# Four moves in the slot schedule of an attention block: an MLP product, a mean and a variance, a key product read by VectorE, a second launch

**Trace summary.** The page is one execution under the profiler, slowest core; times in us unless marked ns, Lnnn a source line. Parts: engine busy times, 40 slices in busy tenths (PEclk is TensorE's granted clock), DMA queues, the critical chain, the costliest instruction groups (busy, mean ns, idle before and its releaser), DMA issues.

```text
span 2287.6 us, 32502 instructions
## 1 busy us (share of the span) xinstructions
PE 2166.3 (95%) x12240; PEld 732.6 (32%) x12240; DVE 1715.4 (75%) x1516; ACT 1533.9 (67%) x2619; POOL 1843.4 (81%) x552
## 2 busy tenths in 40 slices
PE   6788999999999999999999999999999999998988
PEld 3322333333333333323333333333333333332222
DVE  6777777777777777777777777777777777776745
ACT  3466776767677676766767677676766767666663
POOL 3578979989897998979889897998989799787820
PEclk8799999999999999999999999999999999999999
DMA  4101112111111211111121111211111120111100
GB/s 107 32 22 45 38 38 65 47 55 30 38 56 47 65 42 45 44 38 56 47 64 30 43 42 47 65 47 51 34 38 56 47 65 20 46 47 37 56 1 37
DMA packets 66009, 104.64 MB, mean 46 GB/s; under 512 B 23872, under 2 KB 24640, under 8 KB 65856
## 3 DMA queue, kind: packets, MB, share of 16 engines
q1 hardware_dynamic: 65856, 102.57, 15.9%
HBM read 35.14 MB, written 16.78 MB: 23 GB/s over the span
## 4 chain that ended last, share of the span: by engine, by line
PE 75%; ACT 10%; DVE 10%; issue 4%; POOL 1%; SPq 0%; DMA 0%; ACTq 0%; DVEq 0%; POOLq 0%
PE scores_pv L842 34%; PE aux_ps L842 32%; PE scores_q L842 9%; DVE maxima L689 6%; ACT expo L594 4%; ACT pair_sum L513 1%; ACT hidden L599 1%; DVE x L670 1%; ACT L639 1%; ACT L599 1%; DVE z L661 1%; POOL exp_sum L379 1%; ACT hidden L506 1%; DVE y L718 1%; DVE attended L713 0%
## 5 line engine op out<-in xcount | busy, mean ns | idle before, releaser
L594 ACT ACTIVATE expo<-scores_pv 128x512 f32<-128x512 f32 x2048 | 1150.3, 597 | 510.9 <-PE scores_pv L842 498.3
L689 DVE TENSOR_REDUCE maxima<-scores_q 128x3 f32<-128x1536 f32 (+1 forms) x677 | 1180.4, 1744 | 335.7 <-PE scores_q L842 332.8
L379 POOL TENSOR_TENSOR exp_sum<-exp_sum,expo 128x2048 f32<-128x2048 f32 x294 | 1332.5, 4532 | 39.1 <-ACT expo L594 1.7
L842 PE MATMUL scores_pv<-q_stack,k_stack 97*128 97x512 f16 x2048 | 701.4, 385 | 41.0 <-ACT expo L594 33.0
L842 PE MATMUL scores_pv<-expo,v_tok 128*32 128x512 f32 x4096 | 547.0, 606 | 0.0
L379 POOL TENSOR_TENSOR exp_sum<-expo 128x2048 f32<-128x2048 f32 x62 | 281.2, 4536 | 250.8 <-PE aux_ps L842 238.1
L842 PEld LDWEIGHTS scores_pv<-q_stack,k_stack 97*128 97x128 f16 x2048 | 186.3, 97 | 662.2 <-ACT expo L594 491.6
L842 PE MATMUL scores_q<-k_hi,q_hi 32*128 32x512 f16 x2015 | 266.6, 386 | 42.4 <-DVE maxima L689 40.7
L842 PEld LDWEIGHTS scores_q<-k_hi,q_hi 32*128 32x128 f16 x2015 | 68.6, 91 | 392.1 <-issue 351.5
L842 PE MATMUL aux_ps<-pair_sum,mean_ones 128*128 128x256 f32 x496 | 144.2, 398 | 16.7 <-DVE x L670 7.1
L842 PE MATMUL aux_ps<-attended,wo 128*128 128x512 f32 x256 | 133.2, 605 | 2.2 <-DVE attended L713 2.2
(11 more groups left out here) (105 smaller groups left out, 1869.0 us busy)
## 6 DMA issues: line engine op xcount, KB each, us to landing
x<-in_x_dram SPq DMA_DIRECT2D x16, 1024.0 KB, 5.0
q_stack<-q_hi SPq DMA_DIRECT2D x256, 64.0 KB, 2.0
k_stack<-k_hi SPq DMA_DIRECT2D x256, 64.0 KB, 2.0
y<-in_x_dram SPq DMA_DIRECT2D x15, 1024.0 KB, 5.0
out_dram<-y SPq DMA_DIRECT2D x30, 512.0 KB, 2.8
k_stack<-k_lo SPq DMA_DIRECT2D x128, 64.0 KB, 2.0
q_stack<-q_lo SPq DMA_DIRECT2D x128, 64.0 KB, 2.0
x<-in_x_dram SPq DMA_DIRECT2D x2, 512.0 KB, 4.2
```

Of the source, the lines that this page charges most:

```text
L379: add(exp_sum[:], first, expo[:, t % RING], ALU.add).then_inc(tiles_added, 1)
L594: nc.scalar.activation(expo[:, s % RING, j, :], scores_t[:, (COL_TILES * s + j) % BANKS_T, :], ACT.Exp, scale=SCALE).then_inc(exp_ready, 1)
L689: nc.vector.tensor_reduce(maxima[:, of[0]:of[-1] + 1], banks[:, 0:len(of), :], AX.X, ALU.max).then_inc(max_ready, 1)
L842: return nc.tensor.matmul(dst, lhs, rhs, start=start, stop=stop, skip_group_check=True)
```

**Old kernel.**

- median of 3 runs: 2295.06 us (2293.22 to 2295.22)
- profiled execution: 2289.65 us, span 2287.6 us
- TensorE (PE) busy: 2166.3 us, 95%
- GpSimd (POOL) busy: 1843.4 us, 81%
- VectorE (DVE) busy: 1715.4 us, 75%
- ScalarE (ACT) busy: 1533.9 us, 67%
- granted TensorE clock, mean: 0.986

**Reference program.**

```python
B, C, H, W = x.shape                                  # 16, 256, 32, 32
x_tok = jnp.transpose(x.reshape(B, C, H * W), (0, 2, 1))
res = layernorm(x_tok, norm_w, norm_b)
q = jnp.einsum('bsc,hcd->bshd', res, Q_W) + Q_b       # k and v the same way
scale = 1.0 / jnp.sqrt(jnp.float32(C))
qk = jnp.einsum('bshd,bthd->bhst', q, k) * scale
attn = jax.nn.softmax(qk, axis=-1)
o = jnp.einsum('bhst,bthd->bshd', attn, v)
o = jnp.einsum('bshd,hdc->bsc', o, O_W) + O_b
o = o + x_tok
m = layernorm(o, ln2_w, ln2_b)
m = jax.nn.gelu(m @ W1.T + b1, approximate=False) @ W2.T + b2
out = m + o
```

**Patch.** Five edits. `W2_2`, a quarter of the MLP's second product, moves from slot 30 to slot 29, and `NM0` is then the first task of slot 30, so that it stands ahead of the last score tile. In slot 10 `MEAN2_0` comes ahead of `VAR1_0`, which exchanges their PSUM banks and the order in which TensorE makes them. `QK5` (K's third product) gets its high half from VectorE and not from ScalarE, as `QK3` and `QK4` do. The second launch of slot 24 moves to slot 25. And where a slot with two launches follows another one (slot 8, after slot 7), all of its split task now comes ahead of the second launch.

```diff
--- before.py
+++ after.py
@@ -40,18 +40,18 @@
 
 SCHEDULE = {
     0: ["V0"], 1: ["SUM3"], 2: ["V1"], 3: ["MEAN1_0", "MEAN1_1"], 4: ["O0"], 5: ["O1"], 6: ["O2"], 7: ["V2"],
-    8: ["O3"], 9: ["SUM0"], 10: ["VAR1_0", "MEAN2_0"], 11: ["MEAN2_1", "VAR1_1"], 12: ["V3"], 13: ["QK0", "NM1"], 14: ["QK1"],
+    8: ["O3"], 9: ["SUM0"], 10: ["MEAN2_0", "VAR1_0"], 11: ["MEAN2_1", "VAR1_1"], 12: ["V3"], 13: ["QK0", "NM1"], 14: ["QK1"],
     15: ["QK2"], 16: ["VAR2_0"], 17: ["SUM1"], 18: ["VAR2_1"], 19: ["W1_0"], 20: ["W1_1"], 21: ["W1_2"],
     22: ["W1_3"], 23: ["QK3", "QK4"], 24: ["QK5", "QK6"], 25: ["SUM2"], 26: ["W2_0"], 27: ["QK7"], 28: ["W2_1"],
-    30: ["W2_2", "NM0"], 31: ["W2_3"],
+    29: ["W2_2"], 30: ["NM0"], 31: ["W2_3"],
 }
 
-TWO_LAUNCHES = (0, 2, 5, 7, 8, 13, 18, 21, 24, 27, 29)
-FIRST_TWO_LAUNCHES = (0, 2, 4, 5, 7, 8, 9, 10, 13, 18, 21, 24, 27, 29)
+TWO_LAUNCHES = (0, 2, 5, 7, 8, 13, 18, 21, 25, 27, 29)
+FIRST_TWO_LAUNCHES = (0, 2, 4, 5, 7, 8, 9, 10, 13, 18, 21, 25, 27, 29)
 SECOND_AT_END = set(TWO_LAUNCHES)
 
 AFTER_EXP = {11: ["z_hi0"], 13: ["z_hi1"], 5: ["square1_0"], 6: ["square1_1"], 12: ["square2_0"], 14: ["square2_1"]}
-READ_AFTER = {"QK5": 2, "QK6": 3}
+READ_AFTER = {"QK6": 3}
 PAIR_SUMS = {0: [("mean", 1, 0), ("mean", 1, 1)],
              8: [("square", 1, 0), ("square", 1, 1), ("mean", 2, 0), ("mean", 2, 1)],
              12: [("square", 2, 0)], 16: [("square", 2, 1)]}
@@ -59,7 +59,7 @@
 NORMALISE_FIRST = {11}
 Z_LO = {11: 0, 12: 1}
 GELU = {23}
-DVE_HI = {3, 4}
+DVE_HI = {3, 4, 5}
 JOINS = {13: 1, 30: 0}
 
 TAIL = ["SUM3", "O0", "O1", "O2", "MEAN2_0", "O3", "MEAN2_1", "VAR2_0", "VAR2_1"] + [
@@ -1044,6 +1044,9 @@
                     if has(b, "attend"):
                         scores_for_exp(b, s, 3)
                     if s in SECOND_AT_END:
+                        if after_two:
+                            for _ in split:
+                                pass
                         for n, i in launches[1:]:
                             scores_for_max(n, n % 2, i)
                     for _ in split:
```

**Outcome.** The kernel needs nearly the same time, 0.18% more.

| | before | changed |
|---|---|---|
| median | 2294.7 us | 2298.14 us |
| range | 2289.75 to 2296.49 us | 2296.02 to 2301.89 us |
| profiled execution | 2289.65 us | 2297.3 us |

The ratio is 1.0018, with a 95% interval of 1.0011 to 1.0025: the changed kernel is slower by a little.

A forecast was written before the change was run, and what follows sets the result against it. TensorE was taken to bound the kernel almost everywhere, so only its waits could be won: 0.4 + 0.3 + 0.5 = 1.2 us an image, over about 14 images 17 us, so 2279 us, range 2264 to 2296.

The forecast's parts named there:

- the step that it priced at zero: Slots 24 and 25: the second launch's move and QK5's high half on VectorE, counted as nothing for both together.
- the three terms with a price: Gains an image: 0.4 us in slots 8 and 9, 0.3 in slots 29 and 30, 0.5 in slots 10 and 11.
- The second launch in slot 25: Slot 25: it sits behind a reduction that waits for QK6's low half, ahead of long SUM2; nothing counted, together with QK5.
- its strongest case for the other side: Slot 25's launch waits about 1.2 us, W2_2's read delays slot 31: 0.5 us an image lost, 2302 us; slower 0.11.
- QK5's high half by VectorE: Slot 24: VectorE makes it in 2.54 us of idle time, ScalarE reaches its next one some 0.6 us sooner.
- The whole task ahead of slot 8's second launch: Slot 8: O3's second part fills the launch's wait, slot 9's launch meets a later reduction; 0.4 us won of 0.5.
- MEAN2_0 ahead of VAR1_0: Slots 10 and 11: MEAN2_1 no longer needs the bank that the normalisation frees; its 0.5 us an image goes.
- W2_2 in slot 29: Slots 29 and 30: it fills the first launch wait, VectorE becomes the limit; 0.3 us an image won of about 1.0.

The follow-up runs named there:

- the kernel with three edits: Changed kernel with the second launch back in slot 24 and QK5 read by ScalarE again, the three other edits kept: 2287.05 us, ratio 0.9961.

**Why the prediction was wrong.**

It forecast 2279 us and a faster kernel; 2298.14 us and a ratio of 1.0018 were measured. The main cause is the step that it priced at zero: a second launch moved from slot 24 to slot 25, which together with a new reader for QK5 cost 0.69 us an image and turned a gain of 0.36 us into a loss. That step set the sign and put the time outside the stated range. Of the 1.5 us an image between forecast (1.2 won) and measurement (0.34 lost) it explains 0.69; the other 0.85 or so is that the three terms with a price were too large. (The forecast's own sum, 17 us off 2295.06, gives 2278 and not 2279 us, which changes nothing.)

**The second launch in slot 25 (counted as nothing; 1.26 us an image lost, 0.57 of it won back by QK5's new reader, net +0.69).** In the kernel before, slot 24 is the slot behind GELU. ScalarE is the late engine there: TensorE waited 0.62 us for it right behind the launch, and VectorE idled 2.54 us ahead of the second reduction, so a second launch stood there in time that was free. In slot 25 TensorE has its long row sums to do, and VectorE first waits for ScalarE's high half of QK6, makes its low half, then does one reduction of 1.75 us, and only after it may the second launch write the three banks: TensorE stood still for 0.87 us. With the launch moved and QK5 left with ScalarE, slots 24 and 25 took 8.72 us instead of 7.46, and the kernel 2309.55 us. Of these 1.26 us, 0.87 are the launch's wait, and 0.32 are the time that its products take ahead of the row sums (an estimate, from their start at 884.46 to that of the row sums at 884.78). With the launch back in slot 24 and ScalarE reading QK5, they took 7.46 us, and the kernel, with the three other edits kept, ran in 2287.05 us, ratio 0.9961 (0.9946 to 0.9976). Delaying QK6's low half behind the first reduction, and nothing else, cut the wait to 0.42 us, the slots from 8.15 to 7.69 us, and the kernel to 2290.79 us. The prediction did name this wait, as its strongest case for the other side (a loss of 0.5 us an image, 2302 us), and gave it about 1.2 us for two reductions in a row; it was 0.87 us for one reduction that began late. It should have been a term of the sum.

**QK5's high half by VectorE (forecast: ScalarE is some 0.6 us sooner at the next task).** This step was right: it was worth 0.57 us in slots 24 and 25. But it was so only because the launch had left slot 24. With the launch kept there, VectorE took up QK5 behind the second reduction, ScalarE idled 2.97 us for it, slots 24 and 25 took 9.66 us at full clock, and the kernel took 2338.81 us. The product was ready about 4.3 us before it was read: VectorE idled 2.53 us ahead of the reduction, which stood before QK5 in its program, and then took 1.76 us for it. The Trainium skill, page "PSUM — Partial Sum Buffer", section "Engine vs sequencer instructions", says that the queues of ScalarE, VectorE and GpSimd are strictly first in, first out; this trace agrees, with VectorE idle for those 2.53 us while QK5 stood ready.

**The whole task ahead of slot 8's second launch (forecast 0.4 us an image, measured 0.22).** The mechanism was right: the wait of the launch in slot 8 went, VectorE's next reduction moved back, and slot 9's launch waited 0.42 us for it. The size was off because 0.42 us of waiting came back for the 0.55 us that was filled, where the forecast allowed for 0.1. These two differ by 0.13 us, and the slots won 0.22; no run took the rest apart.

**MEAN2_0 ahead of VAR1_0 (forecast 0.5 us, measured 0.19).** TensorE's wait for the bank that the normalisation frees did vanish. But the variance now comes one task later, and with it a chain over two other engines:

```profile
950.15 0.69 ACT L513 ACTIVATE pair_sum<-aux_ps,eps 128x512 f32<-128x512 f32 x1 [1.02 <-PE aux_ps L842]
...
950.87 0.60 ACT L516 ACTIVATE aux_ps<-pair_sum 128x512 f32<-128x512 f32 x1
...
951.50 1.29 DVE L670 TENSOR_TENSOR x<-x,aux_ps 128x512 f32<-128x512 f32 x2 [1.25 <-ACT aux_ps L516]
...
952.83 1.06 ACT L538 ACTIVATE z_hi<-x 128x1024 f16<-128x1024 f32 x1 [0.35 <-DVE x L670]
...
953.79 1.06 ACT L594 ACTIVATE expo<-scores_pv 128x512 f32<-128x512 f32 x2
```

This is the changed kernel, slots 10 and 11. The kernel before had, in the same image:

```profile
946.67 0.68 ACT L513 ACTIVATE pair_sum<-aux_ps,eps 128x512 f32<-128x512 f32 x1
...
951.27 1.06 ACT L594 ACTIVATE expo<-scores_pv 128x512 f32<-128x512 f32 x2
```

In the changed kernel ScalarE takes the logarithm at 950.15, 4.55 us after TensorE began slot 10 at 945.60 (before: 3.42 us after 943.25), VectorE idles 1.25 us for the inverse deviation ahead of the normalisation, and the high halves (952.83) and exponentials of slot 11 stand behind it. The exponentials after the high halves began 8.19 us after slot 10's first score product, before 8.02 us. So 0.3 of the 0.5 us did not come, and the trace points to this chain through ScalarE; no run took it apart.

**W2_2 in slot 29 (forecast 0.3 us won; measured 0.07 us lost, or 0.05 between two kernels that differ in this alone).** The two waits for reductions, 0.42 us each, did go. The prediction looked for the new limit at VectorE; it is ScalarE. Slot 30 lost its only large product, the last score tiles of slot 30 and the first of slot 31 stand close together, and TensorE waits for exponentials ahead of the first two tiles of slot 31 (0.36 us and, by an estimate, 0.28 hidden in the busy time of the pair: 0.88 us where such a pair took 0.60 without a wait), while VectorE idles 0.40 us ahead of its reduction there. W2_2's 1.7 us of TensorE had spread the tiles out.

In sum, two of the five edits win 0.22 + 0.19 us an image, W2_2's move loses 0.07, and the pair in slots 24 and 25 loses 0.69: +0.35 us by the rounded parts. The forecast was -1.2 us. Even with the two edits of slots 24 and 25 taken back, the images gain only 0.36 us, so the three priced terms together were too large by a factor of about three.

**What to carry to other kernels.**

A wait that one engine can fill wins its full length only if the next engine in the chain has time left; follow the delayed instruction until it meets slack, and subtract what it meets. Work that stands where the engine would wait for another anyway, like this second launch behind GELU, can be free there and have a price elsewhere, so before it is moved, ask which engine is late in the slot that receives it. Two edits in one place can each be right only with the other: undo them singly and together.

**What the runs showed of the hardware.**

A stall of TensorE can cost more than its length. In the kernel with the launch in slot 24 and QK5 read by VectorE, TensorE stood still for 2.17 us once an image; in the windows behind it the granted clock was 0.86 and then 0.50 (the lower of 1.2 and 2.4 GHz), and such an image took about 139.5 us. An image with the same stall and a clock that stayed at 1.00 took 137.93 us. The clock thus cost about 1.6 us more, beside the 2.2 us that the stall itself added (such an image took 135.74 us in the kernel with three edits, which lacks the stall). With the launch in slot 25 and QK5 read by ScalarE, the lower clock came in two of thirteen images behind waits of only 0.20 and 0.68 us, and cost each 0.61 us in slots 24 and 25 (9.33 against 8.72); in another image the same two waits left the clock at 1.00. The Trainium skill, page "TensorE: Matmul & The Clock Gate", section "Part 1: The HAM clock gate", gives these two levels for the gate and says that it goes by how busy the engine has been lately. The traces show both levels, and show that equal stalls do not always bring the lower one.
